# Group normalization statistics spread by a table and aggregated by chunk, in a depthwise convolution on eight cores

## The chip, the cores and the metric

One Trainium2 chip; the kernel runs on 8 of its cores, each with its own share of the channels, and nothing is exchanged between them. A core has TensorE (matmuls, PE in the profile), VectorE (DVE), ScalarE (ACT), GpSimd (POOL), SyncE (SP, here the queue of most transfers) and 16 DMA engines. The time is that of the slowest core in microseconds; before the change it is 195.68 us, the median of three runs (194.5, 195.68 and 196.78).

## The reference

`x` is (32, 384, 56, 56) in fp32. Groups of 12 channels are normalized per image, and five depthwise convolutions of the result are summed with biases and added to `x`:

```python
m = jnp.mean(g, axis=(2, 3, 4), keepdims=True)      # g: (B, 32 groups, 12 channels, 56, 56)
s = jnp.var(g, axis=(2, 3, 4), keepdims=True)
v = ((g - m) / jnp.sqrt(s + 1e-5)).reshape(x.shape)
out = dwconv(v, w77, 3, 3) + dwconv(v, w53, 2, 1) + dwconv(v, w35, 1, 2) \
    + dwconv(dwconv(v, w7w, 0, 3), w7h, 3, 0) + dwconv(dwconv(v, w5w, 0, 2), w5h, 2, 0) + bias
return x + out
```

All taps are first folded into one 7x7 filter a channel.

## The kernel before

A core has 48 channels: 4 groups of 12, a group in 3 chunks of 4 channels. The 128 partitions hold 32 images times 4 strips of 14 rows. `xin` has three slots, each a whole group with a halo of three rows above and below each strip; group 3 goes into the slot of group 0 once that has been stored.

**One step is one channel** (`n = 12 g + i`, steps 0 to 47). ScalarE (L637) and GpSimd (L521) normalize channel n+4 into `z`; TensorE transposes channel n+2 in 9 tiles and a rest (L939, L936); ScalarE copies channel n+3 out as fp16 `xT` (L645), VectorE takes the fp16 remainder `xL` of channel n+2 (L821, `low`); TensorE convolves channel n in two halves of the image's width, half 1 first, each with the products of `xT` (L972) and then of `xL` (L985), into `cps`. Half 0 is added to `xin` by VectorE (L829, `add_first_half`), half 1 is copied to `y` by ScalarE (L660) and added by GpSimd (L574). `cps` has one buffer for each half, so the first half of channel n+1 waits for VectorE's addition of channel n (`half_added`), and transposing channel n+2 in step n wants `xL` of channel n.

**Statistics.** While a group is convolved, VectorE runs 21 `bn_stats` pieces of 448 elements for the next group (7 for each chunk, L776), and `N_EARLY` pieces of the group after it. One `bn_aggr` over all 21 pieces (L790) gives a mean and variance per partition, `spread` (L792) lays these out by strip, a matmul with `same` (L994) shares them among the four strips of an image into an unused corner of half 0's bank, and `variance` (L797 to L800) makes the image's. Then a square root on ScalarE (L625) and `reciprocal` and `scale_and_shift` on VectorE (L805 to L815) give `norm`; GpSimd writes the value of the padding (L542) and pads the halo rows at an image's edge (L504), two instructions for a chunk. This runs in every group but the last, for the next group's sake. From here on it is called the handover.

What stands in which step is fixed by constants: `TRIPLE_AT` (step of the aggregate), `SPREAD_AT`, `ROOT_AT`, `RECIP_AT`, `VALUES_AT`, one for each group, and `upto`, which deals the pieces out evenly. In group 0 that gives 3, 4, 3, 4, 3, 4 pieces in steps 0 to 5 and then 14 early ones; in group 1 the 7 left over in three steps and 14 early ones for group 3.

**Order on the engines.** Each engine works through its own list in order and waits where an operand's semaphore asks for it. The first group comes channel by channel (L385). SyncE's list then is: the loads of groups 1 and 2 and the bands of taps of group 0; and for each chunk k of group g, the bands of group g+1's chunk k (after convolution), the store of chunk k (after GpSimd's addition), and the load eight chunks ahead (after the previous chunk's store has landed).

The first group's own statistics run in pieces of 392 elements (L783) as its channels land.

## Time and profile before

| | |
|---|---|
| median of three runs | 195.68 us |
| profiled execution | 195.42 us, span 193.6 us on core 1, the slowest |
| spans of the eight cores | 188.1 to 193.6 us |
| busy, core 1: PE, DVE, ACT, POOL | 166.9, 149.8, 144.3, 131.7 us |
| `bn_stats` L776 | 63 times, 35.6 us busy, 7.8 us idle before it for loads |
| `xL` L821 | 47 times, 63.4 us |
| addition L829 | 48 times of the usual shape, 29.0 us, 20.4 us idle for PE |
| aggregate L790, 21 pieces | 3 times, 719 ns |

The busy shares are means over a run with two parts: in the first some 100 us VectorE carries statistics in nearly each step and the transfers fill the DMA engines; in the rest TensorE is busy without a gap. So they don't tell what bounds a part; the timeline of one engine, read from addition to addition, does. A number in square brackets behind a row is idle time and what ended it.

### The profile page before, as it was taken

What the parts mean: (1) busy time and instruction counts of PE and PEld (TensorE: products, weight loads), DVE (VectorE), ACT (ScalarE), POOL (GpSimd) and SP (SyncE); (2) the same over time, 40 slices, a digit from 0 to 9 for tenths busy, and PEclk for the clock granted to TensorE, in tenths of its full rate; (3) what the DMA queues carried; (4) which work ended last, traced back from release to release, by engine and by line L of the source; (5) the groups of instructions that cost most, each with busy time, mean ns of one, the idle gap of its engine ahead of it and who ended that gap; (6) DMA issues with size and microseconds to landing.
All of it is one profiled execution on the core that took longest, in us unless ns stands there. A gap on an engine that the chain in (4) does not pass through costs nothing.

```text
span 193.6 us, 5050 instructions; the slowest of 8 cores (188.1 to 193.6 us)
## 1 busy us (share of the span) xinstructions
PE 166.9 (86%) x1938; PEld 156.6 (81%) x1938; DVE 149.8 (77%) x251; ACT 144.3 (75%) x185; POOL 131.7 (68%) x174
## 2 busy tenths in 40 slices
PE   0197978795997989998489999999999999999991
PEld 0134677694996879998389999999999999999991
DVE  5787666984999999998197889999775665755752
ACT  7362199797295599998347898997989989899630
POOL 7897059480663789786174888696778978867441
PEclk9999999999699999999958999999999999999997
DMA  5999959999999999998899999882904619071385
GB/s 154 244 303 312 202 176 295 307 276 317 347 281 337 348 300 297 289 245 311 251 263 319 227 288 331 314 267 89 354 4 162 231 31 349 14 292 45 128 326 213
DMA packets 17445, 47.63 MB, mean 246 GB/s; under 512 B 2168, under 2 KB 4701, under 8 KB 17422
## 3 DMA queue, kind: packets, MB, share of 16 engines
q1 hardware_dynamic: 17166, 46.69, 76.5%
q10 hardware_dynamic: 256, 0.63, 0.8%
q8 instruction: 15, 0.25, 0.6%
q14 instruction: 8, 0.07, 0.1%
HBM read 27.84 MB, written 19.47 MB: 244 GB/s over the span
## 4 chain that ended last, share of the span: by engine, by line
PE 44%; SPq 28%; DMA 16%; DVE 5%; issue 2%; ACT 2%; ACTq 1%; DVEq 0%
PE cps L972 19%; PE tps L939 14%; DMA xin<-in_x_dram 13%; SPq L380 11%; PE cps L985 9%; SPq L364 7%; SPq L335 5%; DMA bias_strip<-bstrip 3%; SPq L356 2%; SPq L350 1%; DVE xL L821 1%; DVE xin L829 1%; DVE bns L776 1%; ACT bstrip L696 1%; ACT rstrip L688 1%
## 5 line engine op out<-in xcount | busy, mean ns | idle before, releaser
L972 PE MATMUL cps<-band,xT 122*128 122x168 f16 (+1 forms) x864 | 78.0, 235 | 8.7 <-DVE xin L829 7.9
L574 POOL TENSOR_TENSOR xin<-xin,y 128x490 f32<-128x490 f32 x47 | 53.5, 1138 | 39.0 <-DVE xin L829 39.0
L645 ACT ACTIVATE xT<-tps 120x1280 f16<-120x1280 f32 x47 | 58.1, 1237 | 22.2 <-PE tps L936 22.2
L972 PEld LDWEIGHTS cps<-band,xT 122*128 122x128 f16 x864 | 63.8, 98 | 10.4 <-DVE xin L829 8.8
L821 DVE TENSOR_TENSOR xL<-tps,xT 120x1152 f16<-120x1152 f32 x47 | 63.4, 1349 | 1.8 <-ACT xT L645 1.8
L939 PE MATMUL tps<-ident,z 128*120 128x128 f32 x432 | 56.7, 278 | 2.1 <-ACT z L637 1.2
L939 PEld LDWEIGHTS tps<-ident,z 128*120 128x120 f32 x432 | 48.2, 140 | 3.6 <-issue 3.1
L637 ACT ACTIVATE z<-xin,norm 128x720 f32<-128x720 f32 x48 | 47.7, 995 | 2.1 <-DVE norm L815 1.9
L985 PE MATMUL cps<-band,xL 122*128 122x168 f16 (+1 forms) x432 | 46.6, 235 | 0.0
L829 DVE SCALAR_TENSOR_TENSOR xin<-cps,chan,xin 128x378 f32<-128x378 f32 (+1 forms) x49 | 29.8, 607 | 21.5 <-PE cps L985 21.1
L776 DVE BATCH_NORM_STATS2 bns<-xin 128x6 f32<-128x448 f32 x63 | 35.6, 613 | 7.8 <-DMA xin<-in_x_dram 7.8
L985 PEld LDWEIGHTS cps<-band,xL 122*128 122x128 f16 x432 | 33.0, 99 | 0.2 <-DVE xL L888 0.2
L660 ACT ACTIVATE y<-cps,chan 128x490 f32<-128x490 f32 x47 | 31.3, 667 | 2.1 <-PE cps L985 2.1
L521 POOL TENSOR_SCALAR z<-xin,norm 128x360 f32<-128x360 f32 x48 | 30.9, 644 | 2.2 <-ACT xin L708 1.5
L504 POOL TENSOR_SCALAR xin<-xin,inside,norm 128x672 f32<-128x672 f32 (+1 forms) x22 | 19.3, 878 | 0.1
L1012 PE MATMUL tps<-xin,neighbour 128*128 128x504 f32 x16 | 10.1, 765 | 10.4 <-DMA xin<-in_x_dram 10.3
L1012 PEld LDWEIGHTS tps<-xin,neighbour 128*128 128x128 f32 x16 | 3.5, 246 | 15.5 <-issue 15.5
L783 DVE BATCH_NORM_STATS2 bns<-xin 128x6 f32<-128x392 f32 x24 | 12.5, 557 | 3.5 <-DMA xin<-in_x_dram 3.1
L936 PE MATMUL tps<-ident,zr 128*120 128x128 f16 x48 | 10.5, 223 | 1.3 <-POOL zr L536 1.3
L536 POOL TENSOR_TENSOR zr<-zf,zr 128x160 f16<-128x160 f32 x12 | 5.9, 490 | 8.3 <-ACT zr L652 8.2
L976 PE MATMUL cps<-rband,xT 120*128 120x112 f16 x48 | 10.3, 215 | 0.0
L936 PEld LDWEIGHTS tps<-ident,zr 128*120 128x120 f16 x48 | 6.4, 135 | 1.7 <-POOL zr L536 1.5
(82 smaller groups left out, 81.7 us busy)
## 6 DMA issues: line engine op xcount, KB each, us to landing
out_dram<-xin SPq DMA_DIRECT2D x47, 392.0 KB, 5.2
xin<-in_x_dram SPq DMA_DIRECT2D x18, 560.0 KB, 11.4
xin<-in_x_dram SPq DMA_DIRECT2D x18, 476.0 KB, 12.4
xin<-in_x_dram SPq DMA_DIRECT2D x12, 392.0 KB, 8.9
rband<-rest_strip SPq DMA_DIRECT2D x12, 105.0 KB
band<-taps_strip SPq DMA_DIRECT2D x18, 56.2 KB
band<-taps_strip SPq DMA_DIRECT2D x3, 315.0 KB
band<-taps_strip SPq DMA_DIRECT2D x18, 28.1 KB
```

Of the source, the lines that this page charges most:

```text
L380: sp.dma_start(xin[q::Q, slot, k * CHUNK:(k + 1) * CHUNK, at:at + rows * W], src).then_inc(x_loaded[slot][k], 16)
L521: nc.gpsimd.tensor_scalar(z_tiles(n, NT_ACT, NT), x_tiles(g % XRING, i, NT_ACT, NT), norm[:, g % XRING, 0:1], norm[:, g % XRING, 1:2], ALU ...
L574: nc.gpsimd.tensor_tensor(xs, xs, y[:, i % 2, :].rearrange("p (r w) -> p r w", w=WIDTHS[1]), ALU.add).then_inc(sum_done, 1)
L637: nc.scalar.activation(z_tiles(n, 0, NT_ACT), x_tiles(g % XRING, i, 0, NT_ACT), ACT.Identity, bias=norm[:, g % XRING, 1:2], scale=norm[:, ...
L645: nc.scalar.activation(xT[0:KP, i % 3, :], tps[0:KP, i % 2, 0:(NT + 1) * P], ACT.Copy).then_inc(hi_ready, 1)
L660: nc.scalar.activation(y[:, i % 2, :].rearrange("p (r w) -> p r w", w=WIDTHS[1]), c_half(1), ACT.Identity, scale=chan[:, n:n + 1]).then_in ...
L776: return nc.vector.bn_stats(bns[:, s, :], xin[:, g % XRING, k * CHUNK:(k + 1) * CHUNK, at:at + STAT])
L821: nc.vector.tensor_tensor(xL[0:KP, i % 3, :], tps[0:KP, i % 2, 0:NT * P], xT[0:KP, i % 3, 0:NT * P], ALU.subtract).then_inc(lo_ready, 1)
L829: nc.vector.scalar_tensor_tensor(out=xs, in0=c_half(h), scalar=chan[:, n:n + 1], in1=xs, op0=ALU.mult, op1=ALU.add).then_inc(half_added, 1)
L939: return nc.tensor.transpose(tps[0:KP, i % 2, t * P:(t + 1) * P], z[:, i % 2, t * KP:(t + 1) * KP], ident[:, :])
L972: nc.tensor.matmul(dst[:, :, col:col + cols], xT[0:KB, i % 3, t * P:(t + 1) * P], mats[part][:, :, off:off + cols], start=(t, part) == (sp ...
L985: last = nc.tensor.matmul(dst[:, :, col:col + cols], xL[0:KB, i % 3, t * P:(t + 1) * P], mats[0][:, :, off:off + cols], start=False, stop= ...
```

## The change

A table, `STAT_COUNTS`, says how many pieces VectorE runs in each step; fewer are early (9 and 8 for 14 and 14), and the last group's statistics take seven steps. The triples (count, mean, variance) are taken chunk by chunk: one `bn_aggr` over 7 pieces as soon as the next chunk's first piece has been issued, three sets in `triple`, all shared in one matmul of 36 columns for 12. The aggregate of the last chunk and the spread stand at the end of step 6 in every group, the sharing matmul behind the whole convolution of step 7, and variance, addition, reciprocal, scale and shift follow in VectorE's step 7. ScalarE's square root stands ahead of its `xT` copy in step 7, and GpSimd pads the next group's first chunk ahead of its addition in step 7.

```diff
-    N_EARLY = [14, 14, 0, 0]
-    TRIPLE_AT, SPREAD_AT, ROOT_AT, RECIP_AT, VALUES_AT = zip((5, 7, 7, 7, 7), (2, 4, 4, 5, 4), (2, 4, 4, 5, 4), (2, 4, 4, 5, 4))
-    PAD_STEPS = [{7: [(0, 0), (0, 1)], 9: [(1, 0)], 10: [(1, 1)]}] + [{6: [(0, 0)], 7: [(0, 1)], 9: [(1, 0)], 10: [(1, 1)]}] * (GROUPS - 1)
+    N_EARLY = [9, 8, 0, 0]
+    STAT_COUNTS = [[3, 3, 1, 3, 4, 5, 2, 1, 2, 2, 2, 2],
+                   [2, 2, 2, 2, 2, 1, 1, 1, 2, 2, 2, 1],
+                   [2, 2, 2, 2, 2, 2, 1, 0, 0, 0, 0, 0],
+                   [0] * CG]
+    TRIPLE_AT, SCALE_AT = 6, 7
+    PAD_STEPS = {9: [(1, 0)], 10: [(1, 1)]}
...
-        triple = sb("triple", [P, 3], fp32)
-        spread = sb("spread", [P, Q, 3], fp32)
+        triple = sb("triple", [P, NCH, 3], fp32)
+        spread = sb("spread", [P, Q, NCH * 3], fp32)
...
+                    if i == SCALE_AT and not last_group(g):
+                        pad_values(g + 1)
+                        pool.wait_ge(values_ready, g + 2)
+                        for side in range(2):
+                            pads(g + 1, 0, side)
                     if n < LAST:
                         pool.wait_ge(half_added, n + 1)
                         pool.wait_ge(y_ready, n + 1)
...
                     if there:
                         normalise(g2, i2)
+                    if i == SCALE_AT and not last_group(g):
+                        standard_deviation(g + 1)
                     g2, i2, there = later(g, i, 3)
                     if there:
                         high(g2, i2)
...
-            def aggregate(g):
-                pieces = NSTAT if g else NSTAT_FIRST
-                dve.wait_ge(stat_step, g * N_STAT_STEPS + 1)
+            def aggregate(g, k):
+                pieces = PER if g else CHUNK * PER_FIRST
+                dve.wait_ge(set_done, g * NCH + k + 1)
                 nc.vector.memset(pace[:, :], 0.0)
-                nc.vector.bn_aggr(triple[:, 1:3], bns[:, 0:pieces, :].rearrange("p s v -> p (s v)")).then_inc(triple_ready, 1)
+                nc.vector.bn_aggr(triple[:, k, 1:3], bns[:, k * pieces:(k + 1) * pieces, :].rearrange("p s v -> p (s v)")).then_inc(triple_ready, 1)
...
+            def spread_triples(g):
+                dve.wait_ge(triple_ready, (g + 1) * NCH)
+                nc.vector.tensor_tensor(spread[:, :, :], quarter[:, :].unsqueeze(2).to_broadcast([P, Q, NCH * 3]),
+                                        triple[:, :, :].rearrange("p k v -> p (k v)").unsqueeze(1).to_broadcast([P, Q, NCH * 3]),
+                                        ALU.mult).then_inc(spread_ready, 1)
             def variance(g):
+                dve.wait_ge(quad_ready, g + 1)
                 nc.vector.memset(pace[:, :], 0.0)
-                nc.vector.bn_aggr(mv[:, :], qps).then_inc(stat_step, 1)
-                dve.wait_ge(stat_step, g * N_STAT_STEPS + 2)
+                nc.vector.bn_aggr(mv[:, :], qps).then_inc(mean_ready, 1)
+                dve.wait_ge(mean_ready, g + 1)
...
                 for i in range(CG):
-                    if more[1] and i == SPREAD_AT[g]:
-                        dve.wait_ge(half_done[0], g * CG + i + 1)
+                    if i == SCALE_AT and not last_group(g):
                         variance(g + 1)
                     add_first_half(g, i)
+                    if i == SCALE_AT and not last_group(g):
+                        reciprocal(g + 1)
+                        scale_and_shift(g + 1)
                     g2, i2, there = later(g, i, 2)
                     if there:
                         low(g2, i2)
-                    if more[1] and i == RECIP_AT[g]:
-                        reciprocal(g + 1)
-                        scale_and_shift(g + 1)
-                    for d, s in pieces[upto[i - 1] if i else 0:upto[i]]:
-                        if more[d]:
-                            last = statistics(g + d, s)
-                    if more[1] and i == TRIPLE_AT[g]:
-                        last.then_inc(stat_step, 1)
-                        aggregate(g + 1)
+                    at = sum(STAT_COUNTS[g][:i])
+                    for of, p in pieces[at:at + STAT_COUNTS[g][i]]:
+                        statistics(of, p)
+                        if p >= PER and p % PER == 0:
+                            aggregate(of, p // PER - 1)
+                    if i == TRIPLE_AT and not last_group(g):
+                        aggregate(g + 1, NCH - 1)
+                        spread_triples(g + 1)
...
-                    if h == 0 and share:
-                        share_triples(g + 1, False)
...
-                    convolve(g, i, i == SPREAD_AT[g] and not last_group(g))
+                    convolve(g, i)
+                    if i == SCALE_AT and not last_group(g):
+                        share_triples(g + 1, False)
```

VectorE, the end of step 5 to step 7 of group 0, before (`triple` and `spread` are the statistics ahead of the matmul, `mv` the image's mean and variance, `tmp` and `root` the chain to `norm`):

```order
L790 BN_AGGR triple<-bns 128x2
L792 TENSOR_TENSOR spread<-quarter,triple 128x12 [waits triple_ready]
L829 SCALAR_TENSOR_TENSOR xin<-cps,chan,xin 128x14x27 [waits half_done0]
L821 TENSOR_TENSOR xL<-tps,xT 120x1152 [waits hi_ready]
L776 BN_STATS bns<-xin 128x6 [waits x_loaded2_0,triple_ready]
L776 BN_STATS bns<-xin 128x6
L797 MEMSET pace 128x1 [waits half_done0]
L798 BN_AGGR mv<-cps 128x2
L800 TENSOR_SCALAR tmp<-mv 128x1 [waits stat_step]
L829 SCALAR_TENSOR_TENSOR xin<-cps,chan,xin 128x14x27 [waits half_done0]
L821 TENSOR_TENSOR xL<-tps,xT 120x1152 [waits hi_ready]
L805 RECIPROCAL tmp<-root 128x1 [waits root_ready]
```

The same place now, the end of step 6 to step 7:

```order
L799 BN_AGGR triple<-bns 128x2
L804 TENSOR_TENSOR spread<-quarter,triple 128x36 [waits triple_ready]
L811 MEMSET pace 128x1 [waits quad_ready]
L812 BN_AGGR mv<-cps 128x2
L814 TENSOR_SCALAR tmp<-mv 128x1 [waits mean_ready]
L843 SCALAR_TENSOR_TENSOR xin<-cps,chan,xin 128x14x27 [waits half_done0]
L819 RECIPROCAL tmp<-root 128x1 [waits root_ready]
L824 SCALAR_TENSOR_TENSOR tmp<-tmp 128x1 [waits recip_ready]
L825 TENSOR_SCALAR tmp<-tmp,mv 128x1
L827 TENSOR_SCALAR tmp<-tmp 128x1 [waits newton_step]
L829 TENSOR_SCALAR norm<-tmp 128x2 [waits newton_step]
L835 TENSOR_TENSOR xL<-tps,xT 120x1152 [waits hi_ready]
```

The aggregate and the spread have moved down a step, so that nothing but the wait for the matmul stands between spread and variance, and the chain has moved ahead of `xL`.

TensorE, convolution 7 of group 0, before, from its last product of half 1 to the next transposes:

```order
L985 MATMUL cps<-band,xL 128x14x10
L972 MATMUL cps<-band,xT 128x14x10 [waits half_added]
L972 MATMUL cps<-band,xT 128x14x10
L972 MATMUL cps<-band,xT 128x14x12 x6
L994 MATMUL cps<-spread,same 128x12 [waits spread_ready]
L985 MATMUL cps<-band,xL 128x14x10 [waits lo_ready]
L985 MATMUL cps<-band,xL 128x14x12 x3
L939 MATMUL tps<-ident,z 120x128 [waits lo_ready,z_ready]
```

And now:

```order
L997 MATMUL cps<-band,xL 128x14x10
L986 MATMUL cps<-band,xT 128x14x10 [waits half_added]
L986 MATMUL cps<-band,xT 128x14x10
L986 MATMUL cps<-band,xT 128x14x12 x6
L997 MATMUL cps<-band,xL 128x14x10 [waits lo_ready]
L997 MATMUL cps<-band,xL 128x14x12 x3
L1006 MATMUL cps<-spread,same 128x36 [waits spread_ready]
L953 MATMUL tps<-ident,z 120x128 [waits lo_ready,z_ready]
```

The matmul that shares the triples has moved behind the products of `xL`, and is three times as wide.

## Rows read from the trace of the kernel before

**Rows 1.** Spans and mean granted TensorE clock of three of the eight cores.

```profile
core 0: 192.4 us, clock 0.977
core 1: 193.6 us, clock 0.968
core 7: 190.9 us, clock 0.978
```

**Rows 2.** Page: granted clock and DMA share of core 1 in 40 slices, tenths.

```profile
PEclk9999999999699999999958999999999999999997
DMA  5999959999999999998899999882904619071385
```

**Rows 3.** VectorE's timeline, core 0, 40 to 70 us (start, duration, engine, line, operation).

```profile
41.34 0.60 DVE L829 SCALAR_TENSOR_TENSOR xin<-cps,chan,xin 128x378 f32<-128x378 f32 x1
47.20 1.68 DVE L776 BATCH_NORM_STATS2 bns<-xin 128x6 f32<-128x448 f32 x3 [4.00 <-DMA xin<-in_x_dram]
48.80 0.59 DVE L829 SCALAR_TENSOR_TENSOR xin<-cps,chan,xin 128x378 f32<-128x378 f32 x1
52.69 0.59 DVE L829 SCALAR_TENSOR_TENSOR xin<-cps,chan,xin 128x378 f32<-128x378 f32 x1
61.12 0.60 DVE L829 SCALAR_TENSOR_TENSOR xin<-cps,chan,xin 128x378 f32<-128x378 f32 x1
64.28 0.60 DVE L829 SCALAR_TENSOR_TENSOR xin<-cps,chan,xin 128x378 f32<-128x378 f32 x1
66.70 0.58 DVE L815 TENSOR_SCALAR norm<-tmp 128x2 f32<-128x2 f32 x1
68.26 0.59 DVE L829 SCALAR_TENSOR_TENSOR xin<-cps,chan,xin 128x378 f32<-128x378 f32 x1
```

**Rows 4.** The same of core 0, 88 to 107 us.

```profile
90.65 0.60 DVE L829 SCALAR_TENSOR_TENSOR xin<-cps,chan,xin 128x378 f32<-128x378 f32 x1
95.06 0.63 DVE L776 BATCH_NORM_STATS2 bns<-xin 128x6 f32<-128x448 f32 x1 [2.54 <-DMA xin<-in_x_dram]
102.80 0.61 DVE L829 SCALAR_TENSOR_TENSOR xin<-cps,chan,xin 128x378 f32<-128x378 f32 x1 [0.62 <-PE cps L985]
105.78 0.61 DVE L829 SCALAR_TENSOR_TENSOR xin<-cps,chan,xin 128x378 f32<-128x378 f32 x1
```

**Rows 5.** TensorE's timeline, core 0, around steps 7 and 16.

```profile
61.78 0.73 PE L972 MATMUL cps<-band,xT 122*128 122x140 f16 x8 [1.17 <-DVE xin L829]
96.59 0.73 PE L972 MATMUL cps<-band,xT 122*128 122x140 f16 x8 [1.59 <-DVE xin L829]
97.94 1.87 PE L939 MATMUL tps<-ident,z 128*120 128x128 f32 x9 [0.34 <-DVE xL L821]
```

**Rows 6.** Groups by line and shape, VectorE, core 1 (busy us, mean ns).

```profile
L790 DVE BATCH_NORM_AGGREGATE triple<-bns 128x2 f32<-128x126 f32 x3 | 2.2, 719 | 0.1
L798 DVE BATCH_NORM_AGGREGATE mv<-cps 128x2 f32<-128x12 f32 x4 | 0.8, 209 | 0.5 <-issue 0.5
```

**Rows 7.** VectorE's timeline, core 1, start of the kernel.

```profile
23.83 0.21 DVE L798 BATCH_NORM_AGGREGATE mv<-cps 128x2 f32<-128x12 f32 x1 [0.49 <-issue]
```

**Rows 8.** VectorE's timeline, core 1, handover in group 2: two additions.

```profile
127.94 0.61 DVE L829 SCALAR_TENSOR_TENSOR xin<-cps,chan,xin 128x378 f32<-128x378 f32 x1
134.50 0.60 DVE L829 SCALAR_TENSOR_TENSOR xin<-cps,chan,xin 128x378 f32<-128x378 f32 x1
```

**Rows 9.** TensorE's timeline, core 1: the matmul that shares the triples.

```profile
133.52 0.33 PE L994 MATMUL cps<-spread,same 128*128 128x12 f32 x2
```

**Rows 10.** VectorE's timeline, core 7, wait for group 1's third chunk.

```profile
57.14 1.68 DVE L776 BATCH_NORM_STATS2 bns<-xin 128x6 f32<-128x448 f32 x3 [2.49 <-DMA xin<-in_x_dram]
```

**Rows 11.** GpSimd's timeline, core 0, step 7: the two pads.

```profile
66.35 1.79 POOL L504 TENSOR_SCALAR xin<-xin,inside,norm 128x672 f32<-128x672 f32 x2
```

**Rows 12.** SyncE's queue, core 1: a band load's last issue.

```profile
99.52 0.32 SPq L356 DMA_DIRECT2D rband<-rest_strip  x1
```

**Rows 13.** DMA issues, core 1, 99 to 105 us (median us to landing).

```profile
out_dram<-xin SPq DMA_DIRECT2D x4, 392.0 KB, 10.3
```

More of the change, by code:

```diff
@@ L577, in steps @@
                         rest_low(g2, i2 // CHUNK)
[L578 to L580 removed]
                     if not last_group(g):
[L582 removed]
+                        for k, side in PAD_STEPS.get(i, []):
                             pads(g + 1, k, side)
@@ L761, in _ @@
             nc.vector.memset(warm[:, 0:1], 1.0).then_inc(warm_set, 1)
-            link(nc.vector.memset(triple[:, 0:1], 1.0))
+            link(nc.vector.memset(triple[:, :, 0:1], 1.0))
             dve.wait_ge(ident_ready, 1)
@@ L775, in statistics @@
                 at = HALO + part * STAT
-                return nc.vector.bn_stats(bns[:, s, :], xin[:, g % XRING, k * CHUNK:(k + 1) * CHUNK, at:at + STAT])
+                taken = nc.vector.bn_stats(bns[:, s, :], xin[:, g % XRING, k * CHUNK:(k + 1) * CHUNK, at:at + STAT])
+                if part == PER - 1:
+                    taken.then_inc(set_done, 1)
             def first_statistics(i, part):
@@ L868, in _ @@
             for piece in range(N_LINKED, NSTAT_FIRST):
-                last = first_statistics(piece // PER_FIRST, piece % PER_FIRST)
-            last.then_inc(stat_step, 1)
-            aggregate(0)
-            dve.wait_ge(quad_ready, 1)
+                first_statistics(piece // PER_FIRST, piece % PER_FIRST)
+                k, part = piece // (CHUNK * PER_FIRST), piece % (CHUNK * PER_FIRST)
+                if k and part == 1:
+                    aggregate(0, k - 1)
+            aggregate(0, NCH - 1)
+            spread_triples(0)
             variance(0)
@@ L993, in share_triples @@
                 pe.wait_ge(spread_ready, g + 1)
-                return nc.tensor.matmul(qps, same[:, :], spread[:, :, :].rearrange("p q v -> p (q v)"),
-                                        start=start, stop=True, skip_group_check=True)
+                nc.tensor.matmul(qps, same[:, :], spread[:, :, :].rearrange("p q v -> p (q v)"),
+                                 start=start, stop=True, skip_group_check=True).then_inc(quad_ready, 1)
             pe.wait_ge(ident_ready, 1)
@@ L1021, in _ @@
             shift_halos(3)
[L1022 removed]
+            share_triples(0, True)
             stay_awake(N_AWAKE[1])
```

34 lines of the change are left out of this document (10 added, 24 removed).

## The prediction

> **What bounds the kernel now.** Steps are counted through all groups, 0 to 47; "addition n" is VectorE's addition of the first half of channel n (L829). I read the cores' spans first: the slowest is core 1, core 0 is 1.2 us behind it [rows 1]. Then the slices of the page: the DMA engines are full until about slice 26 of 40, near 126 us, and half idle after that, and the granted clock falls from its 2.4 GHz level in two places, slices 9 to 10 and 20 to 21 [rows 2]. Then VectorE's timeline, addition by addition. In the late part one step costs 2.98 us, and there TensorE is what VectorE waits for [rows 4]. In group 0 the step is VectorE's own: three bn_stats pieces take 1.60 us (47.20 to 48.80), 0.53 each, and a step with four takes 3.89, so a step is 1.77 us plus 0.53 per piece [rows 3]. Two pieces (2.83) fit under TensorE's 2.98, three do not. Twice VectorE stands still for a load: 4.00 us in step 2 for the second chunk of group 1, and 2.54 us in step 15, where the first early piece of group 3 is asked for before its chunk has landed [rows 3, 4]. TensorE cannot run ahead: its first half of channel n waits for addition n-1.
>
> **What the change does to the sum.** I follow core 0.
> - *Step 2 to 4.* The table gives 3, 3, 1, 3 pieces where 3, 4, 3, 4 stood. The second chunk is now asked for in step 3. Addition 3 then comes at TensorE's pace, 41.34 + 2.98 = 44.3; VectorE is at the wait by 46.1 and the chunk lands at 47.20 as before (the queue is full, so nothing in compute moves it). Most of the stall is covered. Addition 4 is at 47.20 + 3 x 0.53 + one chunk aggregate. Aggregates cost 0.719 us over 126 elements and 0.209 over 12 [rows 6], 4.5 ns an element: 42 elements 0.34, with the wait and the pace memset 0.40; 36 elements 0.32. So addition 4 is at 49.2, addition 5 at 53.1 (four pieces), addition 6 at 57.9 (five pieces, 4.42, and 0.40).
> - *Step 6 and 7, the handover.* Step 6 has two pieces, the last aggregate and the spread: 2.83 + 0.40 + 0.25, to 61.4. VectorE now waits for the sharing matmul, which stands behind convolution 7: at the start of the kernel this trip from spread to variance was 0.49 us [rows 7]. Variance took 0.33 (3.16 for the step 61.12 to 64.28, less 2.83) and grows by 0.11 for 36 elements. Addition 7: 62.3. Then the reciprocal chain, 1.15 (64.28 to 68.26 is 3.98, less 2.83), and one piece: addition 8 at 65.8, where it was 68.26 [rows 3]. 2.5 us won.
> - *TensorE in step 7.* It is through convolution 7 at about 59.4 (0.6 for addition 6, 0.9 for its half) and then waits for the spread until 61.5, 2.1 us. Before, an idle time of 1.17 us was followed by no slow groups; one of 1.59 with 0.34 more behind it was followed by transposes of 1.87 us, and that stretch, 97.94 to its next first half, took 1.7 us longer than usual [rows 5]. I take the same 1.7 here. The matmul is 0.33 [rows 9]. First half 8 is then done at 61.5 + 0.35 + 2.98 + 1.7 = 66.5, and TensorE, not VectorE, is late. From here every step has at most two pieces (VectorE's ten steps are 9 x 2.83 + 2.30 + two aggregates 0.80 = 28.6, TensorE's 29.8), so addition 18 is at 66.5 + 29.8 = 96.3 or, with the tails, 96.5. It was at 102.80 [rows 4]: 6.3 us won, since the stall of step 15 and the slow clock behind it are gone. The early pieces of group 3 start in step 19, some 4 us after their chunk's landing.
> - *Handovers of groups 1 and 2*, TensorE at its pace. Before, the one of group 2 cost 134.50 - 127.94 = 6.56 for two steps instead of 5.96: 0.6 [rows 8]. Now: the matmul on TensorE's path 0.35; VectorE's step 7 is 0.49 + 0.44 + 0.51 + 1.15 + 1.27 until the low part of channel 9 is there, 3.9 us from the end of first half 7, while TensorE wants it for its transposes at 0.35 + 2.98 = 3.3. With the tails 0.7, so 1.1 each, two of them: 2.2 - 0.6 = 1.6 lost.
> - *Start.* The last aggregate has 48 elements for 144, 0.4 less, and 0.15 comes back in variance and spread. It ends in the wait for the second chunk: nothing.
> - *GpSimd.* Pads (1.79 [rows 11]) now stand ahead of its addition in step 7. Queued behind them: addition, last tiles, high and low rest of channel 12. ScalarE needs this addition only for y of step 9; the rest is wanted by the transposes in step 10. Counting from the end of first half 7 in a paced group: values 0.9, pads to 2.8, addition 4.0, tiles and rest 5.3, addition 6.4, low rest 6.9, wanted at 7.0 to 7.9. Covered, but barely.
> - *SyncE.* Its store of channels 4 to 7 waits for that addition; with addition 7 two us earlier the two cancel.
>
> Core 0: 192.4 - 6.3 + 1.6 = 187.7. Core 1's second chunk landed 0.8 earlier, so 186.9. Core 7 waited for group 1's *third* chunk until 57.14 [rows 10]; the table does not move that: addition 6 at 57.14 + 5 x 0.53 + 0.40 = 60.2, all behind it 2.3 later than core 0, so about 190.0 less 0.4 for its quicker end, 189.6. Which core draws such a late chunk is chance; I take a slowest core of 188.4, between the two. The profiled execution took 195.42 for a span of 193.6, 1.8 around it, and lies 0.3 below the median of 195.68. Forecast **190.2 us**, 2.8% faster.
>
> **A rule against the change.** The pads now run right beside the reciprocal chain. In step 7 before they did too: pads 66.35 to 68.14, chain inside; only its last link was stretched, 0.58 us [rows 3, 11]. The Trainium skill (SBUF — State Buffer, section SBUF: two separate sides) says that GpSimd and VectorE share one port pair under an exclusive lock that is held for a whole instruction. By that rule the chain would wait out whole pads. The trace shows one stretched link, not five.
>
> **Rivals.**
> 1. *The forecast*: 0.46.
> 2. *Clock stays at its upper level in step 7*: 2.1 us idle lies above the 1.17 that did no harm and close to the 1.59 that did. Then VectorE leads, 1.7 less: 188.5. 0.17.
> 3. *GpSimd's pads hold the chain.* Two pads of 0.9 us that each stop a link put up to 0.7 more on the low part of each handover: 2 us, 192.2. For: the 0.58 link; against: the rest of that chain. This is what the Trainium skill's rule would give. 0.10.
> 4. *Transfers take the place of the stalls.* The queue is full until 126 us [rows 2], and bands are consumed up to 6 us sooner. Core 1's band for group 2's first chunk is issued by 99.84 [rows 12], and stores issued behind it land 10.3 us later [rows 13], 110.2; step 24 would want it near 113. Slack 2.8 us; if loads shift by 4 or 5, one wait of 2 with the slow clock's 1.7 gives 194. 0.11.
> 5. *Slower: the handover misses its consumer.* The low rest of channel 12 has under 1 us of cover. If ScalarE's copy or GpSimd's addition falls a full step behind (2.98), TensorE waits 2.3 and pays 1.7 of clock in each of three groups: 12 us, 202. It decides against the change from a slip of about 1.7 us a group. Against: in step 7 before the same chain started 2 us later in its step and made nobody wait. 0.08.
> 6. *No effect*: the stall moves to step 19 with group 3's chunk later than 100 us, 195. 0.08.
>
> **Numbers.** A measurement of this kernel tells about 1% (2 us) from no change. Faster by over 1% (below 193.7): cases 1, 2, 3, nearly all, and a third of 4, with tails taken off, 0.76. Within 1%: rest of 4, case 6, 0.15. Slower: case 5 and a little more, 0.09. The range runs from 2 us under case 2's (186.5, no late chunk on any core) to case 4's 194.5.
>
> **What the profile will show.** Right: no load wait at additions 15 to 16; addition 4 two us after the second chunk's landing; 0.4 us aggregates; TensorE idle about 2 us ahead of the sharing matmul in step 7, slow groups behind it; two handovers of about 1.1 us; 2.98 everywhere else. Wrong if TensorE waits for a band in steps 20 to 28, for the rest's low part in step 10, or if the second chunk lands at another time.

## The result and the profile after

The changed kernel takes **193.88 us** (median of four runs, 192.31 to 194.6); the kernel before, beside it on the same chip, 196.23 (four runs, 194.5 to 196.8). The ratio is 0.9875, 95% interval 0.9829 to 0.9921: 1.25% faster where 2.8% was forecast. On a second chip the same kernel had a median of 196.31 against 198.25, 1.0% lower. Ratios with an interval count only executions in the fast state, in which neither die is over 1% longer than the other at a lower clock and which lie within 1.5% of the kernel's fastest; on the second chip two of six count, and theirs is 0.9785 (0.9715 to 0.9855).

The spans of the cores in the profiled run of after (194.15 us, 1.8 around the span):

```profile
core 0: 189.1 us, clock 0.988
core 1: 188.1 us, clock 0.991
core 2: 192.3 us, clock 0.995
core 3: 188.8 us, clock 0.982
core 6: 191.5 us, clock 0.981
core 7: 192.4 us, clock 0.991
```

Core 0 gained 3.3 us, but core 7, in the middle of the field before [rows 1], is now the slowest. VectorE's timeline of core 0, where [rows 3, 4] stood for before:

```profile
44.30 0.61 DVE L843 SCALAR_TENSOR_TENSOR xin<-cps,chan,xin 128x378 f32<-128x378 f32 x1 [0.58 <-PE cps L997]
47.84 0.63 DVE L781 BATCH_NORM_STATS2 bns<-xin 128x6 f32<-128x448 f32 x1 [1.67 <-DMA xin<-in_x_dram]
49.66 0.59 DVE L843 SCALAR_TENSOR_TENSOR xin<-cps,chan,xin 128x378 f32<-128x378 f32 x1
58.18 0.59 DVE L843 SCALAR_TENSOR_TENSOR xin<-cps,chan,xin 128x378 f32<-128x378 f32 x1
66.82 0.61 DVE L843 SCALAR_TENSOR_TENSOR xin<-cps,chan,xin 128x378 f32<-128x378 f32 x1
96.71 0.61 DVE L843 SCALAR_TENSOR_TENSOR xin<-cps,chan,xin 128x378 f32<-128x378 f32 x1 [0.58 <-PE cps L997]
```

These are additions 3, 4, 6, 8 and 18 and, in the second row, the wait for the second chunk. It lands 0.6 us later than before, yet only 1.67 of the 4.00 us of waiting are left. The wait at step 15, 1.3 to 4.8 us on six of the eight cores before, stands on none. Addition 18 comes at 96.71 for 102.80. Over the eight cores it comes at 96.4 in the mean, where it was 101.3 (5.4 us sooner on cores 0 to 3, 4.3 on cores 4 to 7). Part of that gain of 4.9 us is then given back in two places.

**The handovers.** From addition 18 on, an undisturbed step takes 2.988 us on every core, so whatever an interval has above that can be read off. From addition 30 to the last the eight cores take 49.15 us before and 50.85 after, 1.7 more; from 18 to 30 an undisturbed core takes 37.56, 1.7 above twelve even steps. So each handover of groups 1 and 2 costs 1.7 us, where the one of group 2 cost 0.6 [rows 8]. The place in group 1 on core 0 of after, first TensorE, then VectorE, then GpSimd:

```profile
99.22 0.44 PE L997 MATMUL cps<-band,xL 122*128 122x140 f16 x4
99.79 0.41 PE L1006 MATMUL cps<-spread,same 128*128 128x36 f32 x2
100.03 1.18 PE L953 MATMUL tps<-ident,z 128*120 128x128 f32 x9
104.15 1.17 PE L953 MATMUL tps<-ident,z 128*120 128x128 f32 x9 [0.94 <-DVE xL L835]
```

```profile
99.54 0.20 DVE L804 TENSOR_TENSOR spread<-quarter,triple 128x36 f32<-128x36 f32 x1
100.25 0.32 DVE L812 BATCH_NORM_AGGREGATE mv<-cps 128x2 f32<-128x36 f32 x1 [0.51 <-issue]
101.38 0.48 DVE L824 SCALAR_TENSOR_TENSOR tmp<-tmp 128x1 f32<-128x1 f32 x1
102.08 0.68 DVE L829 TENSOR_SCALAR norm<-tmp 128x2 f32<-128x2 f32 x1
102.66 1.34 DVE L835 TENSOR_TENSOR xL<-tps,xT 120x1152 f16<-120x1152 f32 x1
```

```profile
100.95 1.79 POOL L509 TENSOR_SCALAR xin<-xin,inside,norm 128x672 f32<-128x672 f32 x2
102.70 1.13 POOL L584 TENSOR_TENSOR xin<-xin,y 128x490 f32<-128x490 f32 x1
```

TensorE's convolution ends at 99.50. It waits for the spread, and its transposes start at 100.03, 0.53 later; a step on they wait 0.94 us for `xL`, which stands behind the chain. These two make 1.5 of the 1.7; where the other 0.2 lies is not traced. And two links of the chain are long: L824 ends at 101.86, when GpSimd's first pad is through (100.95 + 0.90 = 101.85), and L829 at 102.76, with the second (102.74). By shape, over all four handovers of the slowest core:

```profile
L829 DVE TENSOR_SCALAR norm<-tmp 128x2 f32<-128x2 f32 x4 | 2.3, 566 | 0.1
L824 DVE SCALAR_TENSOR_TENSOR tmp<-tmp 128x1 f32<-128x1 f32 x4 | 1.7, 413 | 0.1
```

**A band.** Three cores, 2, 5 and 7, lose 2.9, 3.2 and 5.1 us in steps 24 and 25. TensorE and SyncE's queue of core 7:

```profile
115.79 0.88 PE L986 MATMUL cps<-band,xT 122*128 122x168 f16 x10 [3.30 <-DMA rband<-rest_strip]
118.27 2.13 PE L953 MATMUL tps<-ident,z 128*120 128x128 f32 x9
```

```profile
100.82 0.39 SPq L361 DMA_DIRECT2D rband<-rest_strip  x1
```

Issued at 100.82, the rest's band of group 2's first chunk is there at 115.8, 15 us later; the clock falls behind the wait (the nine transposes took 2.13 us for the usual 1.15). The cores that issued it at 94.1 to 99.1 do not wait, the three that issued it at 99.5, 100.8 and 101.7 do. In the kernel before these three issued it 2.1 to 4.1 us sooner and reached addition 23 2.5 to 4.8 us later, and no core waited for it.

### The profile page after: what moved, and what is told of

The parts are those of the page before. It is cut to its first block, busy times and chain, and to the rows that moved or that the text cites. A ratio compares the mean times of both kernels' runs of the same rounds, so it can differ in the third digit from the quotient of the medians.

```text
span 192.4 us, 5072 instructions; the slowest of 8 cores (188.1 to 192.4 us)
## 1 busy us (share of the span) xinstructions
PE 164.5 (86%) x1938; PEld 154.6 (80%) x1938; DVE 152.4 (79%) x267; ACT 144.5 (75%) x185; POOL 131.8 (69%) x174
## 4 chain that ended last, share of the span: by engine, by line
PE 43%; DMA 22%; SPq 16%; DVE 14%; issue 3%; POOL 1%; DVEq 0%
PE cps L986 19%; PE tps L953 13%; PE cps L997 9%; DMA rband<-rest_strip 8%; DMA xin<-in_x_dram 7%; DMA chan_dram<-chcol 7%; DVE bns L781 5%; DVE xL L835 5%; SPq L390 4%; SPq L385 4%; SPq L340 3%; DVE xin L843 2%; SPq L369 2%; SPq L355 1%; PE cps L990 1%
## 5 line engine op out<-in xcount | busy, mean ns | idle before, releaser
L986 PE MATMUL cps<-band,xT 122*128 122x168 f16 (+1 forms) x864 | 76.8, 233 | 6.3 <-DMA rband<-rest_strip 4.1
L986 PEld LDWEIGHTS cps<-band,xT 122*128 122x128 f16 x864 | 62.8, 97 | 7.9 <-DMA rband<-rest_strip 4.5
L953 PE MATMUL tps<-ident,z 128*120 128x128 f32 x432 | 56.0, 276 | 3.9 <-DVE xL L835 2.6
L781 DVE BATCH_NORM_STATS2 bns<-xin 128x6 f32<-128x448 f32 x63 | 36.1, 609 | 1.0 <-DMA xin<-in_x_dram 1.0
L997 PEld LDWEIGHTS cps<-band,xL 122*128 122x128 f16 x432 | 32.4, 97 | 0.1
L1024 PE MATMUL tps<-xin,neighbour 128*128 128x504 f32 x16 | 10.3, 780 | 10.1 <-DMA xin<-in_x_dram 10.1
L547 POOL TENSOR_TENSOR norm<-outside,mv 128x2 f32<-128x2 f32 x4 | 0.8, 195 | 10.8 <-DVE mv L812 10.8
```

The source lines that it names most:

```text
L781: taken = nc.vector.bn_stats(bns[:, s, :], xin[:, g % XRING, k * CHUNK:(k + 1) * CHUNK, at:at + STAT])
L953: return nc.tensor.transpose(tps[0:KP, i % 2, t * P:(t + 1) * P], z[:, i % 2, t * KP:(t + 1) * KP], ident[:, :])
L986: nc.tensor.matmul(dst[:, :, col:col + cols], xT[0:KB, i % 3, t * P:(t + 1) * P], mats[part][:, :, off:off + cols], start=(t, part) == (sp ...
L997: last = nc.tensor.matmul(dst[:, :, col:col + cols], xL[0:KB, i % 3, t * P:(t + 1) * P], mats[0][:, :, off:off + cols], start=False, stop= ...
```

## Experiments

Twelve runs on three chips, two of which repeat a kernel unaltered. "Mean core" is the mean span over all cores and executions, "slowest" the mean of the slowest core's. Times are medians of all executions; the ratio is to the kernel before on the same chip and, as above, counts only some executions.

| chip, kernel | us | executions, counted | mean core | slowest | ratio, 95% interval |
|---|---|---|---|---|---|
| a, before | 198.22 | 13, 11 | 193.1 | 196.6 | |
| a, bands first | 195.41 | 4, 4 | 190.8 | 193.5 | 0.9858 (0.9778 to 0.9939) |
| a, chain behind low | 194.83 | 4, 3 | 189.3 | 193.3 | 0.9829 (0.9754 to 0.9904) |
| a, clock held | 196.92 | 10, 9 | 191.0 | 194.4 | 0.9911 (0.9862 to 0.9961) |
| a, table only | 196.47 | 4, 3 | 191.6 | 194.8 | 0.9897 (0.9805 to 0.9990) |
| b, before | 195.84 | 23, 3 | 190.7 | 193.6 | |
| b, pads after scale | 193.37 | 1 | 188.6 | 191.5 | none |
| b, third chunk ahead | 193.48 | 12, 11 | 188.9 | 191.4 | 1.0034 (0.9955 to 1.0112) |
| b, combined | 191.18 | 12, 10 | 187.5 | 189.3 | 0.9895 (0.9819 to 0.9971) |
| b, before with third chunk | 195.91 | 4, 4 | 190.8 | 194.6 | 1.0209 (1.0078 to 1.0341) |
| c, before | 198.25 | 11, 11 | 193.1 | 196.4 | |
| c, changed again | 196.31 | 6, 2 | 191.1 | 194.2 | 0.9785 (0.9715 to 0.9855) |
| c, combined again | 193.63 | 6, 4 | 189.1 | 192.1 | 0.9732 (0.9679 to 0.9785) |
| c, two transfers only | 196.63 | 6, 3 | 190.4 | 194.6 | 0.9851 (0.9791 to 0.9912) |
| c, short stores | 194.50 | 6, 5 | 189.9 | 192.6 | 0.9788 (0.9735 to 0.9841) |

In "clock held" and "b, before" one execution each, of 216.43 and 209.82 us, is left out of the two columns of spans. Of these runs the changed kernel itself is on chip c alone. Its ratio in the result, 0.9875 (0.9829 to 0.9921), overlaps with those of all four kernels of chip a, so these are not told from it by their times; what they show, they show in their traces. On chip b the ratios rest on three of 23 executions of the kernel before, its quickest (191.8 to 194.4 us), and come out 0.013 to 0.021 above what the medians of all executions give.

"Step n: +x" below is the time from addition n-1 to n above 2.988 us in the profiled run.

### Bands first

```diff
+            BANDS_AHEAD = {(0, 2): (1, 0), (1, 0): (1, 1)}
...
+                        if (g, k) in BANDS_AHEAD:
+                            next_bands(*BANDS_AHEAD[(g, k)])
                         before = g if k else g - 1
                         wait(sp, x_stored[(k - 1) % NCH], (before + 1) * (16 * Q))
                         load(g2, g2 % XRING, k2)
```

The bands of group 2's chunks 0 and 1 are issued ahead of the loads that stood before them.

> The changed kernel, with SyncE's list altered in two places: the bands of group 2's first and second chunk are issued ahead of a load of x instead of behind it. Theory A (the changed kernel's slowest cores are made by the wait for the band at step 24, 2.9 to 4.1 us on three cores of eight): the row is gone, all cores end within 187.5 to 191.5 us, the time is near 191.5, 1 to 1.5% under the changed kernel's 193.9, ratio to the kernel before 0.970 to 0.980. Rival B (the slowest core is set by late chunks of x and slow clocks, and a band wait only stands where another would): time within 0.5% of the changed kernel, ratio 0.985 to 0.990. Rival C (what is moved ahead only moves the wait to the load behind it): VectorE waits for group 3's second chunk in step 23 instead, no gain.

Measured: no core waits for a band at step 24; instead four wait for group 3's third chunk at step 28 (+0.6 to +2.8). The ratio, 0.9858, is not the 0.970 to 0.980 expected. The slowest core was another, with +5.9 at step 6, where VectorE waited for group 1's third chunk:

```profile
59.21 0.63 DVE L788 BATCH_NORM_STATS2 bns<-xin 128x6 f32<-128x448 f32 x1 [4.21 <-DMA xin<-in_x_dram]
```

So the order of the queue decides the wait at step 24, and what was moved back is late next. Group 1's third chunk is loaded before the edit's place in the queue; that it was late here is not the edit's doing.

### The chain behind the low part

```diff
-                    if i == SCALE_AT and not last_group(g):
-                        reciprocal(g + 1)
-                        scale_and_shift(g + 1)
                     g2, i2, there = later(g, i, 2)
                     if there:
                         low(g2, i2)
+                    if i == SCALE_AT and not last_group(g):
+                        reciprocal(g + 1)
+                        scale_and_shift(g + 1)
```

> The changed kernel, with VectorE's chain to scale and shift behind the fp16 remainder of channel 9 in step 7, where the handover before had it. Theory A (of 1.7 us per handover 0.94 is TensorE waiting at its transposes of step 9 for that remainder, which stands behind a chain of 1.5 us): the wait is gone, a handover of groups 1 and 2 costs 0.7 to 0.9 instead of 1.7, cores without a band wait end 2 us sooner (three handovers, the first partly hidden), but cores with one wait that much longer, so that the time falls by under 1%. Rival (the scale comes 1.3 us later and makes ScalarE's or GpSimd's first tiles of the next group late): a new wait for the low rest at step 10, handover no cheaper.

Measured: the wait of 0.94 us is gone, and one of 0.34 for `xL` stands a step later (core 5); a handover costs 1.3 us in group 1 and 1.0 in group 2, for 1.7, but not the 0.7 to 0.9 expected. The chain now meets a longer instruction of GpSimd's. VectorE and GpSimd, core 1:

```profile
142.05 0.15 DVE L819 RECIPROCAL tmp<-root 128x1 f32<-128x1 f32 x1
142.24 1.20 DVE L824 SCALAR_TENSOR_TENSOR tmp<-tmp 128x1 f32<-128x1 f32 x1
143.66 0.23 DVE L829 TENSOR_SCALAR norm<-tmp 128x2 f32<-128x2 f32 x1
```

```profile
142.29 1.13 POOL L584 TENSOR_TENSOR xin<-xin,y 128x490 f32<-128x490 f32 x1
```

A link of 128x1 takes 1.20 us and ends at 143.44, when the addition ends (143.42). L829, with no instruction of GpSimd's beside it, takes 0.23. What the handover would cost without that meeting is not shown.

### The clock held

```diff
+                    if i == SCALE_AT and g == 0:
+                        for t in range(30):
+                            nc.tensor.matmul(cps[:, 0, 392:472], ident16[:, :], ident16[:, 0:80], start=True, stop=True)
                     if i == SCALE_AT and not last_group(g):
                         share_triples(g + 1, False)
```

> The changed kernel, with 30 small matmuls without use between convolution 7 of group 0 and the sharing matmul, where TensorE otherwise stands idle for 1.9 us. Theory A (that idle time lets the clock fall on half of the cores and costs them up to 1.7 us): granted clock 1.0 on all cores between step 7 and step 9, steps 8 and 9 at 3.8 and 2.9 us on all cores instead of up to 5.4, cores 3, 4 and 6 of the profile 1 to 1.6 us sooner, others unchanged; the time falls by 0.3 to 0.5% at most. Rival (the clock falls for another reason, or the cores are held by what comes after): same spread of step 8 over the cores.

Measured: ratio 0.9911 (0.9862 to 0.9961), no gain to be seen over the changed kernel. In the changed kernel TensorE is idle 1.92 to 1.93 us ahead of the sharing matmul on all cores, and what follows differs. Cores 3 and 7 of after:

```profile
60.02 0.64 PE L1006 MATMUL cps<-spread,same 128*128 128x36 f32 x2 [1.92 <-DVE spread L804]
60.46 2.15 PE L953 MATMUL tps<-ident,z 128*120 128x128 f32 x9
```

```profile
60.38 0.41 PE L1006 MATMUL cps<-spread,same 128*128 128x36 f32 x2 [1.92 <-DVE spread L804]
60.63 1.18 PE L953 MATMUL tps<-ident,z 128*120 128x128 f32 x9
```

From 60 to 66 us the granted clock is 0.50 on core 3 and 1.00 on core 7. Cores 0, 3, 4 and 6 drop to the lower level at once (2.15 us for nine transposes), core 1 in the midst of the transposes (1.34), and cores 2, 5 and 7 stay at 2.4 GHz. With the 30 matmuls the idle time left is at most 0.85 us; four cores then run the transposes in 1.18, and the other four in 1.41 to 2.15. These four had waited longer for VectorE in the convolution just before (2.40 us on core 0, 3.1 to 3.7 on 3, 6 and 7), where in the changed kernel most waited 0.94; core 2 had waited 3.96 and ran that convolution slow (1.26 us for eight products that take 0.73 at the upper level) but no longer the transposes. Step 8 is +0.8 on all eight cores, where it was +0.8 to +2.4. So in step 8 the idle time ahead of the matmul is worth 0 to 1.6 us by the core; on core 0, which dropped, it was 0.15. The slow stretches that are left follow earlier waits of TensorE. Why equal idle times drop it on one core and not on another stays open.

### The table only

The kernel before with the change's table of pieces, and its handover at the steps of the change. All else is as before: one aggregate over 21 pieces, sharing between the two halves, the chain behind `low`, the pads behind GpSimd's addition.

```diff
+    N_EARLY = [9, 8, 0, 0]
+    STAT_COUNTS = [[3, 3, 1, 3, 4, 5, 2, 1, 2, 2, 2, 2],
...
+    TRIPLE_AT, SPREAD_AT, ROOT_AT, RECIP_AT, VALUES_AT = zip(*[(6, 7, 7, 7, 7)] * 4)
+    PAD_STEPS = [{7: [(0, 0), (0, 1)], 9: [(1, 0)], 10: [(1, 1)]}] * GROUPS
...
+                upto = [sum(STAT_COUNTS[g][:i + 1]) for i in range(CG)]
```

> The kernel before, with the new table of pieces alone: one aggregate over 21 pieces at the end of step 6, the sharing matmul inside convolution 7, variance ahead of step 7's addition and the chain behind the remainder, pads behind GpSimd's addition. Theory A (the gain is the table's, which takes group 3's early pieces out of step 15 and shortens the stall of step 2, and the new form of the handover costs more than the old): as fast as the changed kernel or faster, ratio to the kernel before 0.978 to 0.988, handovers of groups 1 and 2 at 0.6 to 0.9 us instead of 1.7, band waits at step 24 as long or longer. Rival (aggregating by chunk and scaling behind convolution 7 carry the gain): no better than the kernel before by over 0.5%.

Measured: ratio 0.9897 (0.9805 to 0.9990), which does not tell this kernel from the changed one. No core waits for group 3's chunk at step 15, and addition 18 comes at 97.4 us in the mean of the cores, against 101.3 and 96.4 in the first two profiles, on another chip. So most of the gain up to there is the table's; between these two profiles 1.0 us is left for aggregating by chunk and the new handover of group 0.

On undisturbed cores a handover costs 2.1 us in group 1 and 1.8 in group 2, and steps 7 and 8 of group 0 are +2.5 and +1.8, where the changed kernel has +1.5 to +1.7 and +0.8 to +2.4. That misses my 0.6 to 0.9. In the kernel before, the aggregate stood in step 2 of a group, the matmul in step 4 and the scale in step 5; now they stand in 6, 7 and 7, just ahead of step 8, in which the next group's first channel is normalized. TensorE of core 0 now waits for the spread, which it did not before [rows 9]:

```profile
100.48 0.39 PE L997 MATMUL cps<-spread,same 128*128 128x12 f32 x2 [0.76 <-DVE spread L796]
```

So the old handover was cheap where it had a step or two of slack in front of the matmul and of its consumer. Place and spacing changed together here, and no run parts them. At the new place the new form is the cheaper by 0.4 and 0.1 us, and in group 0 by 0.1 to 1.9, least where the clock falls.

### Pads after scale

```diff
                         pool.wait_ge(values_ready, g + 2)
+                        pool.wait_ge(norm_ready, g + 2)
```

> The changed kernel, with GpSimd's two pads of step 7 (and with them its addition) held back until scale and shift are written. It measures the disputed cost by itself: what VectorE's chain loses to GpSimd instructions that run beside it. Theory A (a GpSimd instruction on SBUF holds a lock that a VectorE instruction with SBUF operands must wait out: in the changed kernel L824 ends when the first pad ends and L829 when the second does, in the run with the chain behind the remainder L824 takes 1.2 us and ends with GpSimd's addition): L824 takes 0.22 us, not 0.48, L829 0.23, not 0.68, in all three handovers, TensorE's wait for the remainder in step 9 falls from 0.94 to about 0.3, but the pads end 1 us later and may show as a wait in step 10. Rival (the two are long for a reason of their own, such as a late semaphore): durations as in the changed kernel.

Measured, one execution: 193.37 us. The two links are short:

```profile
L830 DVE TENSOR_SCALAR norm<-tmp 128x2 f32<-128x2 f32 x4 | 0.9, 228 | 0.1
L825 DVE SCALAR_TENSOR_TENSOR tmp<-tmp 128x1 f32<-128x1 f32 x4 | 0.9, 219 | 0.1
```

566 and 413 ns in the mean with the pads beside them, 228 and 219 without: the pads stretch them. TensorE's wait for `xL`, 0.94 us in the changed kernel, is 0.7 shorter, core 0:

```profile
101.61 1.17 PE L954 MATMUL tps<-ident,z 128*120 128x128 f32 x9 [0.24 <-DVE xL L836]
```

So step 20 falls from +0.8 to +0.1. Most of that, 0.5, is lost again in steps 22 and 34, presumably behind GpSimd, which is now later, and each handover costs 1.5 us for 1.7. Band waits of +4.5 and +3.7 at step 24 on cores 2 and 7 made these two the slowest, at 191.5, with the others at 186.8 to 188.8.

### The third chunk ahead

```diff
                 load(e // NCH, e // NCH, e % NCH, Q_FIRST if e == NCH else 0)
-                if e - NCH + 1 < NCH:
-                    load_bands(e - NCH + 1)
+                if e == NCH:
+                    load_bands(1)
+                if e == NCH + 2:
+                    load_bands(2)
```

> The changed kernel, with one exchange in SyncE's first list: the load of group 1's third chunk is issued ahead of group 0's last bands instead of behind them, so 3.7 us sooner by the issues of the trace. Theory A (in each run the slowest core is the one whose transfers come late, most often at the third chunk in step 5: additions 5 to 6 then take up to 9 us instead of 4.6): that interval is 4.6 us on nearly all cores, the slowest core falls by 1 to 2.5 us, ratio to the kernel before 0.972 to 0.983. Rival B (the transfers are late as a whole; what is sooner in step 5 is later elsewhere, as bands at step 24 or the band of step 8): other waits grow, the time is within 0.5% of the changed kernel's. Rival C (the late chunk is a disturbance of one DMA engine that order does not touch): intervals of 7 to 9 us on one or two cores as before.

Measured: step 6 is +1.6 on all eight cores, late on none. What is left are the second chunk on two cores (step 4: +3.4, +2.8) and the band at step 24 on three (+1.0 to +4.0). By all executions the kernel is 1.2% quicker than the one before (193.48 to 195.84), by the ratio of the counted ones not at all; beside the changed kernel, which chip b did not run, its time says nothing.

### Combined

The last edit, the band of group 2's first chunk ahead of the load before it, and the chain behind `low`.

> The changed kernel with three edits: third chunk ahead of the last bands, the bands of group 2's first chunk ahead of the load of group 3's second, VectorE's chain behind the remainder. Theory A (late transfers at steps 5 and 24 set the slowest core, handovers cost the rest): spans of 186 to 190 us on all cores, ratio to the kernel before 0.962 to 0.975, better than each alone. Rival (the queue is full and only passes the wait on): ratio 0.98 or above, new waits at steps 20 or 28.

Measured: 191.18 us against 195.84, 2.4% lower, and by the counted executions 1.0% (0.9895, short of the 0.962 to 0.975 expected). In the profiled execution the eight cores are at 185.9 to 187.8:

```profile
core 0: 187.8 us, clock 0.996
core 3: 185.9 us, clock 0.991
```

No wait for the third chunk, none for the band at step 24, handovers of 1.3 and 1.0. Three cores wait for the next band, at step 28 (+0.5 to +0.9), as the rival had it, but shortly.

### Before with the third chunk ahead

The exchange of the two bands alone, made in the kernel before.

> The kernel before, with the same exchange of the third chunk and the last bands. Theory A (in the kernel before the slowest cores are made in step 15, where group 3's first chunk is asked for, and a late third chunk is covered by that later stall): no gain clear of noise, ratio 0.99 to 1.00. Rival (the lateness in step 5 set the time before as well): ratio 0.985 or less.

Measured: no gain, 195.91 against 195.84, and 2.1% above by the counted executions. The wait of step 15 is there still, longer on core 0 than in [rows 4], where it was 2.54:

```profile
94.86 0.63 DVE L778 BATCH_NORM_STATS2 bns<-xin 128x6 f32<-128x448 f32 x1 [5.04 <-DMA xin<-in_x_dram]
```

Two cores now wait for group 2's first chunk in step 6 (1.1 and 1.9 us). An earlier third chunk does not help while the early pieces wait for a chunk of group 3; it is the table that takes this wait away, as the run with the table only shows.

### The changed kernel again, and three beside it

The changed kernel, unaltered, on chip c.

> The changed kernel once more, unaltered, on the chip on which the next three run. Theory (gain of the table about 4 us on the undisturbed core, given back in part by a core that waits for a transfer): 0.985 to 0.99 of the kernel before, 193.5 us where that is 196, and at least one core with a wait for a load in step 3 or 5 or for a band in step 24 that ends up the slowest; the cores without such a wait end at 187 to 189.5. Rival (the gap between the forecast and the first result was the draw of the chip): 0.97 to 0.98.

Measured: 196.31 us, given with the result; in the profiled execution step 4, 6 or 24 is late on six of eight cores, and cores 4 to 6 reach their first addition about 2 us after the others.

The combined kernel, unaltered.

> The version with the third chunk of group 1 and the first band of group 2 issued earlier and the chain behind the low part, once more beside the changed kernel itself. Theory (its gain is the removal of two late transfers and 0.5 us a handover): 2 to 2.5 us under the changed kernel on this chip, a ratio of 0.973 to 0.98 to the kernel before, slowest core under 189.5 us and cores within 2.5 us of each other. Rival (its 191.2 was a good draw of a chip on which the kernel before ran irregularly): within 1 us of the changed kernel.

Measured: ratio 0.9732 (0.9679 to 0.9785), faster than the kernel before; by medians 2.3%, after 2.4% on the other chip. Against the changed kernel the median is 2.7 us lower and the mean core 2.0, but the intervals of the two ratios, 0.9732 and 0.9785, overlap. The narrow field does not repeat: one core in the profiled run lost 2.0 us at step 16, for a band, and 2.8 at step 24, where VectorE waited 3.10 us for group 3's second chunk, and the slowest core is at 192.1 in the mean where under 189.5 was expected.

The combined kernel with the chain where the change has it.

> The changed kernel with the two transfers exchanged and VectorE's chain left where the change has it. Theory (late transfers set the slowest core, the chain 0.5 us in each of two handovers and less in the first): 1.0 us above the version with the chain moved as well and 1 to 1.5 us under the changed kernel; handovers of groups 1 and 2 at 1.6 to 1.8 us as in the changed kernel. Rival (the chain carries the whole gain): at the changed kernel's time, since stretches that the transfers free are waited for elsewhere.

Measured: ratio 0.9851 (0.9791 to 0.9912); the median, 196.63, is not under the changed kernel's, the mean core is 0.8 us lower. Moving the chain as well brings 1.2 on the mean core and 3.0 on the median, and the two ratios' intervals do not meet. At step 24 cores 0, 3, 4 and 7 lose 1.0 to 3.2 us again, though no longer for the band. VectorE, core 0:

```profile
118.51 0.63 DVE L790 BATCH_NORM_STATS2 bns<-xin 128x6 f32<-128x448 f32 x1 [3.55 <-DMA xin<-in_x_dram]
```

That is the second chunk of group 3, whose load now stands behind the band. My expectation missed here: in this profiled execution the exchange only changed which transfer was late at step 24.

And the changed kernel with short stores of groups 0 and 1, which leaves three quarters of these two groups' output unwritten:

```diff
+                size = PIX // 4 if g < 2 else PIX
...
-                              [[C * H * W, B], [H * W, CHUNK], [1, PIX]])
+                              [[C * H * W, B], [H * W, CHUNK], [1, size]])
```

> The stores of groups 0 and 1 write only the first quarter of each strip; three quarters of these two groups' output are left out, all waits stay. Theory (a full queue makes the transfers of steps 24 and later late): no core waits for a band in step 24 and none for a load after step 12, the waits of steps 3 to 6 stay as they are since hardly a store lies ahead of those loads; slowest core 189 to 191 us where only a late third chunk is left, 190.5 to 192.5 for the run, 1 to 2 us under the changed kernel. Rival (what makes a band late is the time of its issue on SyncE, behind the wait for a store to land or for GpSimd's addition, not the bytes ahead of it): band waits of 2 to 4 us in step 24 as before and the time of the changed kernel.

Measured: 194.50 us against 196.31 for the changed kernel and 1.3 less on the mean core; the ratios of the two, 0.9788 and 0.9785, do not differ. No core waits at step 24 for anything. The band is issued at 90.5 to 95.0 instead of 94.1 to 101.7, presumably since the stores that SyncE waits for land sooner; so fewer bytes ahead and an earlier issue come together, and this run does not tell them apart. The late third chunk stays on three cores (step 6: +1.9 to +3.5).

## Why the prediction was wrong

The sum to addition 18 held. Forecast and measured, core 0: addition 4 at 49.2 and 49.66, addition 6 at 57.9 and 58.18, addition 8 at 66.5 and 66.82, addition 18 at 96.5 and 96.71. The aggregate of 42 elements takes 340 ns (0.34 forecast), that of 48 takes 368, the wait of step 15 is gone, and each step but the handovers takes 2.988 us. Group 3's chunk was not late (rival 6). Nor did the handover miss its consumer at step 10 (rival 5). At addition 8 there is luck in it: the clock cost core 0 some 0.4 us in steps 7 and 8, not the 0.7 by which it set TensorE behind VectorE in my sum, and VectorE's way was 0.4 longer than I had it (on cores 2, 5 and 7, whose clock stayed up, additions 6 to 8 take 8.26 us for 7.9).

Three terms failed.

1. **The handover's price, 1.1 us each.** It is 1.7 each, a loss of 3.4 - 0.6 = 2.8 where I had 1.6; this, and 0.2 less won by addition 18, put core 0 at 189.1 and not 187.7. The sharing matmul moves the transposes by 0.53 (I had 0.35, leaving out that TensorE waits for the spread even in a paced group), and the wait for `xL` is 0.94 (0.6 to 0.7).
2. **The rule that I set aside.** The pads hold two links of the chain, 0.26 and 0.45 us more than the 0.22 of each when alone: 0.7 a handover, the price of rival 3. I dismissed it since "only its last link was stretched" before. But that holds for group 0 alone: in group 1 L810, the same operation as L824, was stretched, beside GpSimd's normalization, core 0 of the kernel before:

```profile
100.73 0.47 DVE L810 SCALAR_TENSOR_TENSOR tmp<-tmp 128x1 f32<-128x1 f32 x1
100.56 0.64 POOL L521 TENSOR_SCALAR z<-xin,norm 128x360 f32<-128x360 f32 x1
```

Both end at 101.20. And I read the 0.58 us of L815 [rows 3] as a stretched link without asking when it ended: 66.70 + 0.58 = 67.28, and the first of the two pads [rows 11] ends at 66.35 + 0.90 = 67.25. The Trainium skill (SBUF — State Buffer, section SBUF: two separate sides) says that GpSimd shares a port pair with a VectorE operation that has two SBUF inputs or runs in a 2-port mode, under an exclusive lock that whichever starts first holds for the whole instruction. So the rule names some links of the chain and not all five, and one stretched link was no evidence against it. The trace agrees: L824, with two inputs in SBUF, and L829 end with GpSimd's instruction within 0.03 us, and the reciprocal, with one input, took 0.15 us beside the same pads. Whether L829, with one input, ran in a 2-port mode no run shows. Without the pads beside the chain the wait for `xL` fell by the full 0.7, but the handover by only 0.2, since 0.5 came back two steps later.
3. **The slowest core, 188.4 us.** That lay 0.7 above core 0's forecast. In four runs of after the slowest is at 191.9 in the mean, 2.2 above the mean core (189.64). I had weighed one source of spread, group 1's third chunk, and put the band of step 24 (rival 4) at 0.11 with a slack of 2.8 us from the issue time of one core. It was this that set the slowest core of the profiled run: core 7, with no late third chunk this time, was 1.8 us ahead of core 0 at addition 18 (94.86 to 96.71) and fell 5.1 behind in steps 24 and 25. What set the slowest core in the other three executions is not on record. The band took 15 us to land where the stores of [rows 13] had 10.3, the issue times differ by 7.6 us from core to core, and no slack of 2.8 covers both.

And one was right only in part: TensorE's idle time ahead of the sharing matmul was 1.9 us on all cores (2.1 forecast), but the clock fell fully on four of eight only (rival 2 on three of the others), and cost 0 to 1.6 us in step 8 instead of 1.7.

Put together, from 190.2 to 193.9 us: 1.2 for the handovers and 1.5 for the slowest core, which lies 2.2 above the mean one where I had 0.7 above core 0. Most of the last 1.0 is the rest by which the mean core, 189.6, lies above the forecast 187.7: late chunks, bands and the clock, which differ by core and which I cannot divide. That the handovers' loss is real and can in part be removed, the moved chain shows: 1.2 us on the mean core between two kernels that differ in nothing else, with ratios of 0.9732 and 0.9851 whose intervals do not meet. That single late transfers can be moved, the profiled runs of the third chunk ahead, of the combined kernel on chip b and of the short stores show; that the median falls by it, none does. How much each late transfer adds I cannot say: the kernel with two of them exchanged was no faster than the changed one.

## What to carry to other kernels

When compute is pulled ahead of a full transfer queue, list for every later consumer the latest issue and the slowest landing over all cores, not those of one core; the program's time is the slowest core's, and the next late transfer takes the place of the one removed. Work that two engines do beside each other is to be read by its ends: a tiny VectorE instruction that ends with a GpSimd instruction, as in the five places read here, may be waiting for it, even if the profile calls it busy; the run that parts the two decides. A piece of work that was cheap at one place can be dear at another (0.6 us and 1.8 to 2.1 for the same handover), so measure the distance to its consumer there. And run the parts of a change by themselves: here the table alone gave what the whole gave, within the noise.

## What the hardware showed

- VectorE's `scalar_tensor_tensor` on 128x1 fp32 values in SBUF took 0.22 us alone, 0.48 beside a GpSimd pad and 1.20 beside a GpSimd addition of 1.13 us; `tensor_scalar` on 128x2 took 0.23 alone and 0.68 beside a pad. The profile counts them as busy all the time. A reciprocal of 128x1 took 0.15 us and a `tensor_scalar` of 128x1 0.14 beside the same pads.
- The same 1.92 us of idle TensorE brought the granted clock to its lower level on some cores and not on others in one execution.
- The same load issued at the same point of the program landed without a wait on five cores and 3 us too late on three; core spans of one kernel differ by 4.3 us in one execution.
